# Cross attention's operand stacks: the way they are filled, the place of the far bias, and the order of transfers and projections

### What is the reference?

```python
q = (dst @ Wq.T).reshape(B, T_q, H, D_K)          # dst = layernorm(x)
k = (src @ Wk.T).reshape(B, T_k, H, D_K)          # src = ctx
v = (src @ Wv.T).reshape(B, T_k, H, D_K)
scores = jnp.einsum('bqhd,bkhd->bhqk', q, k)
scores = scores + rel_bias[:, rp_bucket][None]
scores = jnp.where(mask, scores, -1000000000.0)
attn = jax.nn.softmax(scores, axis=-1)
out = jnp.einsum('bhqk,bkhd->bqhd', attn, v).reshape(B, T_q, H * D_K)
x = x + out @ Wo.T
```

### What does the change do?

The stacks are filled by six SBUF-to-SBUF transfers straight from the parts, with a third buffer for the parts; `parts_dram` is not used in this stage. The bias of the farthest bucket is subtracted from the band table on the host side (`hot_tail`), and one value of three parts per head goes into three rows of the key stack. The rows of the query stacks that stood for it are set to one, by a memset of rows 96 to 127, on DVE for batch 0 and on POOL for the others. The value projection moves behind the first query projection, the identity load behind the first x load, the second and third band parts behind the first query stack. The input weights and the context lie in the space of `probs`.

```diff
-    wa = t("wa", [P, 3, DC, D])
+    probs = t("probs", [P, 2, HG, T])
+    wa = probs[:, 0].rearrange("p h n -> p (h n)")[:, 0:3 * DC * D].rearrange("p (w c d) -> p w c d", w=3, c=DC)
+    ctxl = probs[:, 1, 0:2].rearrange("p h n -> p (h n)").rearrange("p (c b n) -> p c b n", c=DC, b=B)
...
-    parts = [t(f"parts{a}", [P, 3, DC, T], BF16) for a in range(2)]
+    parts = [t(f"parts{a}", [P, 3, DC, T], BF16) for a in range(3)]
...
-    hot = early[0:BUCKETS, 64:64 + 2 * (512 + TT * TT)].bitcast(F32)
+    hot = early[0:BUCKETS, 64:64 + 2 * 513].bitcast(F32)
...
-    K, V = 0, 1
+    K, V = 0, 3
 
     def turn_of(b):
-        return 2 + 2 * b
+        return 1 if b == 0 else 2 + 2 * b
 
     def q_of(b):
-        return 3 + 2 * b
+        return 2 if b == 0 else 3 + 2 * b
...
         sp.dma_start(wa[:, 1], i["wa"][:, 1]).then_inc(wk_in.sem, 16)
+        sp.dma_start(flip[:], i["flip"]).then_inc(flip_in.sem, 16)
         sp.dma_start(wa[:, 2], i["wa"][:, 2]).then_inc(wv_in.sem, 16)
-        sp.dma_start(flip[:], i["flip"]).then_inc(flip_in.sem, 16)
         sp.dma_start(wao[:], i["wao"]).then_inc(wao_in.sem, 16)
...
     def begin_vector(dve):
 
+        dve.memset(q6[0][ROW_MASK:P], 1.0).then_inc(*row_ones.up())
         dve.wait_ge(*mask_in(0, 1))
...
-        def store(n):
+        def stack(n):
+
+
+            dst, placed, order = (k6, k_in, K_PARTS) if n == 0 else (q6[n - 1], q_in[n - 1], Q_PARTS)
             for s in range(3):
                 sp.wait_ge(*part_ready[s](0, n + 1))
-                b, o = (0, 0) if n == 0 else (n - 1, 1)
-                store_part(sp, parts_dram, b, o, s, parts[n % 2][:, s]).then_inc(stored.sem, 16)
-
-        def load(n):
-            sp.wait_ge(*stored(0, n + 1))
-            dst, placed = (k6, k_in) if n == 0 else (q6[n - 1], q_in[n - 1])
-            for slot, s in enumerate(K_PARTS if n == 0 else Q_PARTS):
-                sp.dma_start(dst[slot:STACK:len(Q_PARTS)].rearrange("p h n -> p (h n)"),
-                             parts_dram[max(n - 1, 0), min(n, 1), s]).then_inc(placed.sem, 16)
+                for slot in range(len(order)):
+                    if order[slot] == s:
+                        sp.dma_start(dst[slot:STACK:len(order)].rearrange("p (h x) n -> p h (x n)", x=2),
+                                     parts[n % 3][:, s].rearrange("p c n -> p (c n)")).then_inc(placed.sem, 16)
...
+        sp.wait_ge(*linear_ready(0, 4))
+        sp.dma_start(linear_dram.rearrange("s h n -> h s n"), linear).then_inc(tables_out.sem, 16)
         sp.wait_ge(*mask_ready(0, 1))
         for b in range(B):
             sp.dma_start(k6[ROW_MASK:ROW_MASK + 1, :, b * P:(b + 1) * P], spread(maskrow[b:b + 1], H)).then_inc(k_in.sem, 16)
-        sp.dma_start(k6[ROW_FAR:TAIL_ROWS + 2], spread(key_ones[:], H)).then_inc(k_in.sem, 16)
-        sp.wait_ge(*linear_ready(0, 4))
-        sp.dma_start(linear_dram.rearrange("s h n -> h s n"), linear).then_inc(tables_out.sem, 16)
+        sp.dma_start(k6[TAIL_ROWS:TAIL_ROWS + 2], spread(key_ones[:], H)).then_inc(k_in.sem, 16)
         sp.wait_ge(*far_spread(0, 1))
         sp.dma_start(far_dram, far_rows).then_inc(tables_out.sem, 16)
         sp.wait_ge(*tables_out(0, 1))
-        for b in range(B):
-            sp.dma_start(q6[b][ROW_MASK:TAIL_ROWS], far_dram.rearrange("h s n -> s h n")).then_inc(q_in[b].sem, 16)
         bias_band(0)
-        store(0)
-        load(0)
-        for b in range(B - 1):
-            if b < 2:
-                bias_band(b + 1)
-            store(1 + b)
-            load(1 + b)
+        sp.dma_start(k6[ROW_FAR:TAIL_ROWS], far_dram.rearrange("h s n -> s h n")).then_inc(k_in.sem, 16)
+        stack(0)
+        stack(1)
+        bias_band(1)
+        bias_band(2)
+        stack(2)
         send_shift(0)
-        store(B)
-        load(B)
-        for group in range(1, GROUPS):
+        stack(3)
+        send_shift(1)
+        stack(4)
+        for group in range(2, GROUPS):
             send_shift(group)
 
     def gpsimd(pool):
-        for b in range(B):
+        norm.root(pool, 0, 0, neghalf)
+        pool.wait_ge(*norm.rstd_ready(0, 1))
+        pool.memset(q6[1][ROW_MASK:P], 1.0).then_inc(*row_ones.up())
+        pool.wait_ge(*row_ones(0, 2))
+        for b in range(1, B):
             norm.root(pool, 0, b, neghalf)
+        pool.wait_ge(*norm.rstd_ready(0, B))
+        for b in range(2, B):
+            pool.memset(q6[b][ROW_MASK:P], 1.0).then_inc(*row_ones.up())
...
-                pe.wait_ge(*band_in(0, 3))
+                pe.wait_ge(*band_in(0, 1))
                 for u in range(HG):
                     maximum(0, u)
                 turn_max(0)
             pe.wait_ge(*xt_ready(0, b + 1))
+            if b == 1:
+                pe.wait_ge(*part_ready[0](0, 2))
+                pe.wait_ge(*rest_ready(0, 2))
+            project(pe, ps, bank_pair(q_of(b)), wa[:, 0], xnt[b % 2]).then_inc(*q_ps.up())
             if b == 0:
+                pe.wait_ge(*wv_in(0, 1))
                 pe.wait_ge(*part_ready[0](0, 1))
                 pe.wait_ge(*rest_ready(0, 1))
-            project(pe, ps, bank_pair(q_of(b)), wa[:, 0], xnt[b % 2]).then_inc(*q_ps.up())
+                tokens(pe, ps, bank_pair(V), wa[:, 2], ctxl.rearrange("p c b n -> p c (b n)")).then_inc(*v_ps.up())
...
-            if n >= 2:
-                act.wait_ge(*stored(0, n - 1))
-            act.activation(parts[n % 2][:, 0], ps[:, bank:bank + 2, :], ACT.Copy).then_inc(*part_ready[0].up())
+            if n == 3:
+                act.wait_ge(*k_in(0, 1))
+            if n == 4:
+                act.wait_ge(*q_in[0](0, 1))
+            act.activation(parts[n % 3][:, 0], ps[:, bank:bank + 2, :], ACT.Copy).then_inc(*part_ready[0].up())
...
+        remainder(1, q_ps, 1, bank_pair(q_of(0)))
         normalised(1)
-        for b in range(B - 1):
+        third_part(1)
+        for b in range(1, B - 1):
+            normalised(b + 1)
             remainder(1 + b, q_ps, b + 1, bank_pair(q_of(b)))
-            if b + 2 < B:
-                normalised(b + 2)
             third_part(1 + b)
...
+    hot_tail = np.zeros((BUCKETS, 513), f)
+    hot_tail[:, :512] = hot[:, :512]
+    hot_tail[BUCKETS - 1, :512] -= 1
+    hot_tail[BUCKETS - 1, 512] = 1
```

More of the change, by code:

```diff
@@ L308, in build @@
         linear_dram = nc.dram_tensor("linear_dram", (3, H, 512), BF16).ap()
-        far_dram = nc.dram_tensor("far_dram", (H, 4, T), BF16).ap()
+        far_dram = nc.dram_tensor("far_dram", (H, 3, T), BF16).ap()
         mask_dram = nc.dram_tensor("mask_dram", (B, T), BF16).ap()
@@ L634, in S @@
         return Signal(nc, outer, "tail_" + name, per_turn, size)
-    wa = t("wa", [P, 3, DC, D])
+    probs = t("probs", [P, 2, HG, T])
+    wa = probs[:, 0].rearrange("p h n -> p (h n)")[:, 0:3 * DC * D].rearrange("p (w c d) -> p w c d", w=3, c=DC)
+    ctxl = probs[:, 1, 0:2].rearrange("p h n -> p (h n)").rearrange("p (c b n) -> p c b n", c=DC, b=B)
     wao = t("wao", [P, NG // 2, D])
-    ctxl = t("ctxl", [P, DC, B, P])
     flip = t("flip", [P, P])
@@ L646, in tail_cross @@
     xnt = [t(f"xnt{a}", [P, DC, T]) for a in range(2)]
-    parts = [t(f"parts{a}", [P, 3, DC, T], BF16) for a in range(2)]
+    parts = [t(f"parts{a}", [P, 3, DC, T], BF16) for a in range(3)]
     rest = t("rest", [P, DC, T])
     v1 = t("v1", [P, B, H, 2 * DH])
-    probs = t("probs", [P, 2, HG, T])
     ot = t("ot", [P, 2, NG // 2, T])
@@ L659, in tail_cross @@
     maskrow = t("maskrow", [B, P], BF16)
-    key_ones = t("key_ones", [5, T], BF16)
+    key_ones = t("key_ones", [2, T], BF16)
     ones_b = t("ones_b", [B, 1])
@@ L667, in tail_cross @@
     relb = early[0:BUCKETS, 0:2 * H].bitcast(F32)
-    hot = early[0:BUCKETS, 64:64 + 2 * (512 + TT * TT)].bitcast(F32)
+    hot = early[0:BUCKETS, 64:64 + 2 * 513].bitcast(F32)
     linear = early[0:H, 2048:2048 + 3 * 512].rearrange("h (s n) -> h s n", s=3)
     linear_rest = early[0:H, 3584:3584 + 1024].bitcast(F32)
-    far_rows = early[0:H, 4608:4608 + 4 * T].rearrange("h (s n) -> h s n", s=4)
-    farb = early[0:H, 6656:6656 + 3 * TT].rearrange("h (s k) -> h s k", s=3)
-    farr = early[0:H, 6720:6720 + 2 * TT].bitcast(F32)
+    far_rows = early[0:H, 4608:4608 + 3 * T].rearrange("h (s n) -> h s n", s=3)
+    farb = early[0:H, 6656:6656 + 3]
+    farr = early[0:H, 6720:6720 + 2].bitcast(F32)
     at = tail_entries()
@@ L688, in tail_cross @@
     flag_ps = S("flag_ps", 1)
-    ones_ready = S("ones_ready", 5)
+    ones_ready = S("ones_ready", 4)
+    row_ones = S("row_ones", B)
     table_ps = S("table_ps", 1)
@@ L697, in tail_cross @@
     band_in = S("band_in", 3, 16)
-    k_in = S("k_in", 1, 16 * (6 + B + 1))
-    q_in = [S(f"q_in{b}", 1, 16 * 7) for b in range(B)]
+    k_in = S("k_in", 1, 16 * (6 + B + 2))
+    q_in = [S(f"q_in{b}", 1, 16 * 6) for b in range(B)]
     k_ps, v_ps, t_ps, q_ps = S("k_ps", 1), S("v_ps", 1), S("t_ps", B), S("q_ps", B)
@@ L705, in tail_cross @@
     rest_ready = S("rest_ready", B + 1)
-    stored = S("stored", B + 1, 16 * 3)
```

(62 more changed lines are left out.)

### What did one profiled run look like?

One profiled execution on the slowest core, in us unless ns is written; L12 is line 12 of the kernel. 1 busy time (PEld: TensorE's weight loads), 2 busy tenths in 40 slices (PEclk: granted clock), 3 DMA queues, 4 the chain that ended last, 5 costly groups with the idle time before them and its releaser, 6 DMA issues. The chain is left out here.

```text
span 1112.4 us, 11774 instructions
## 1 busy us (share of the span) xinstructions
PE 736.6 (66%) x3984; PEld 455.7 (41%) x3985; DVE 513.1 (46%) x1051; ACT 251.7 (23%) x333; POOL 141.4 (13%) x119
## 2 busy tenths in 40 slices
PE   5447998666767667622888878797351096969680
PEld 2124665344544445401433334343341065656450
DVE  4534886355469554672747466573630010110103
ACT  2302332041013410130341515234110031212110
POOL 1000000011022110320000000000405511111101
PEclk9867999788878788765896969889555599989795
DMA  8883000780003000035312213000032133333307
GB/s 174 211 225 87 3 3 4 292 285 0 1 1 113 0 0 0 0 128 128 87 29 59 58 29 86 0 1 0 1 123 100 64 105 120 103 115 105 122 1 245
DMA packets 59120, 89.10 MB, mean 80 GB/s; under 512 B 9015, under 2 KB 47015, under 8 KB 57698
## 3 DMA queue, kind: packets, MB, share of 16 engines
q1 hardware_dynamic: 53409, 79.85, 24.1%
q10 hardware_dynamic: 2592, 4.00, 1.3%
q0 software_dynamic: 3072, 4.67, 1.2%
HBM read 62.32 MB, written 29.74 MB: 83 GB/s over the span
## 5 line engine op out<-in xcount | busy, mean ns | idle before, releaser
L458 DVE TENSOR_REDUCE mx_sb<-ps 128x1 f32<-128x384 f32 (+3 forms) x176 | 109.1, 641 | 56.7 <-PE ps L1926 53.9
L389 PE MATMUL ps<-k6d_sb,q6d_sb 96*128 96x128 bf16 (+3 forms) x256 | 88.0, 383 | 64.7 <-DMA k6d_sb<-ones_sb 40.3
L443 ACT ACTIVATE probs_sb<-ps 128x1024 f32<-128x1024 f32 (+3 forms) x128 | 85.0, 703 | 171.5 <-PE ps L1930 171.0
L2190 PE MATMUL ps<-xt_sb,w_sb 128*128 128x128 f32 (+1 forms) x256 | 77.7, 465 | 9.5 <-issue 8.0
L288 PE MATMUL ps<-ident_sb,xn_sb 128*128 128x128 f32 x160 | 31.5, 369 | 77.4 <-DVE xn_sb L245 44.4
L2197 PE MATMUL ps<-w_sb,hid_sb 128*128 128x256 f32 x320 | 75.7, 399 | 0.9 <-ACT hid_sb L2235 0.9
L2235 ACT ACTIVATE hid_sb<-ps,b_sb 128x128 f32<-128x128 f32 (+1 forms) x64 | 33.7, 527 | 187.9 <-PE ps L2190 187.0
L2301 DVE COPY xt_sb<-ps 128x1024 f32<-128x1024 f32 x8 | 9.8, 1224 | 140.3 <-PE ps L2179 140.3
L389 PEld LDWEIGHTS ps<-k6d_sb,q6d_sb 96*128 96x128 bf16 x256 | 28.3, 111 | 110.9 <-DVE mx_sb L458 56.0
L410 PE MATMUL ps<-q6d_sb,k6d_sb 98*128 98x512 bf16 (+3 forms) x256 | 66.9, 322 | 7.6 <-ACT probs_sb L443 7.5
L2197 PEld LDWEIGHTS ps<-w_sb,hid_sb 128*128 128x128 f32 x320 | 63.9, 202 | 11.4 <-issue 1.7
(11 more groups left out here) (218 smaller groups left out, 1258.7 us busy)
## 6 DMA issues: line engine op xcount, KB each, us to landing
w_sb<-in_w SPq DMA_DIRECT2D x16, 1024.0 KB, 8.1
parts_dram<-parts_sb SPq DMA_DIRECT2D x39, 256.0 KB, 2.4
k6d_sb<-parts_dram SPq DMA_DIRECT2D x24, 256.0 KB, 4.0
q_sb<-parts_dram SPq DMA_DIRECT2D x18, 256.0 KB
q6d_sb<-parts_dram SPq DMA_DIRECT2D x18, 256.0 KB, 3.9
queues<-zeros_sb SPq DMA_DIRECT2D x1, 4352.0 KB, 26.1
x_sb<-queues SPq DMA_DIRECT2D x8, 544.0 KB, 8.6
returned<-zeros_sb SPq DMA_DIRECT2D x1, 4096.0 KB, 37.3
```

The lines of the kernel that those rows point to most:

```text
L389: m = pe.matmul(ps[:, bank, x * n:(x + 1) * n], q6[0:rows_max, h, qt * P:(qt + 1) * P], k6[0:rows_max, h, k0:k1], start=x == 0, stop=False ...
L443: act.activation(probs[:, u % 2, 2 * pair:2 * pair + 2, lo:T], ps[:, bank:bank + 2, lo:T], ACT.Exp, **factor(kt)).then_inc(*way.probs_read ...
L458: dve.tensor_reduce(mx[:, first:first + (len(items) - 1) * apart + 1:apart], ps[:, 4 + entry % 2, 0:len(items) * (k1 - k0)].rearrange("p ( ...
L2190: m = pe.matmul(ps[:, 2 + f % 2, 0:n], w1[:, a, c, f * P:(f + 1) * P], xt[:, a, c, 0:n], start=c == 0, stop=c == DC - 1)
```

### How fast was the old version?

| what | value |
| --- | --- |
| median of 3 runs | 1111.47 us (1110.21 to 1115.68) |
| profiled execution, its own time | 1114.49 us |
| profiled execution, span | 1112.4 us |
| mean granted TensorE clock | 0.802 of full speed |
| PE busy | 736.6 us (66%) |
| DVE busy | 513.1 us (46%) |
| ACT busy | 251.7 us (23%) |
| POOL busy | 141.4 us (13%) |
| DMA | 89.10 MB, mean 80 GB/s |

### What did the forecast say?

Transfers were taken to bound the cross attention up to its first scores. Stores 10 + turn through DRAM 9 - DVE/ACT chain 2 - memset 3 = 14 us, plus 3 us from bands: about 17 us, 1094 us (1083 to 1106).

### Faster or slower?

The edit cost 0.58% of the run time.

The change makes the kernel slower by a little: 1119.19 us (median of 13 runs, 1113.64 to 1123.61) against 1113.1 us for the kernel before (median of 13, 1108.97 to 1115.76). The ratio is 1.0058, with a 95% interval of 1.0043 to 1.0074. The profiled execution took 1123.61 us, with a span of 1121.6 us, so it lies at the upper end of the runs; the positions of its events are compared with the span of before, 1112.4 us, and sums of durations with the medians.

The account below looks back on a forecast made before the run.

Parts of the forecast that it names:

- what the transfers bring: Cross attention up to its first scores: 10 us for removed stores and 9 us for no turn through DRAM.
- What bounds the stretch: Cross attention up to its first scores: transfers bound it, DMA 91% busy at 229 GB/s between 35 and 63.5 us.
- Stores and the turn through DRAM: Ahead of the first scores: nine stores removed, 10 us; K stacks sent from SBUF, not stored and reloaded, some 9 us.
- the chain of DVE and ACT: Split of the last Q, ahead of the first scores: it then ends last and loses about 2 us of the gain.
- The way to a loss that the prediction named: Filling the stacks: SBUF transfers at a third of load rate, first scores near 95 us, 1121 us; slower had chance 0.06.
- Band parts off the path: Ahead of the first maximum: two band parts leave its path, 3 us gained.
- The memset on DVE: Ahead of the look at the mask: 8192 bf16 on 32 rows delay the branch 2 to 5 us, 3 in the sum.
- The step that failed: The POOL memsets on the query stacks: the prediction gives them no term in its sum.
- The sign: Cast of the mask in the kernel before: the prediction cites only its start at 2.14 us.

### Why was the prediction wrong, and where it held?

The prediction said 1094 us (1083 to 1106); the kernel took 1119.19 us, 0.58% slower than before. It held in what the transfers bring, by size, and failed in the memsets.

**The main cause.** The change sets rows of the query stacks to one by memset: one on DVE ahead of the branch and three on POOL. With these rows filled by transfers, and all else as changed, the kernel took 1091.23 us in place of 1119.19 us, or 1.6% less than before (1111.3 us on the same chip). By the ratios to the kernel before, the memsets cost 24.4 us (give or take 4 us), and the rest of the change gains about 18 us. The difference is the measured loss.

**What bounds the stretch.** The prediction said that transfers bound the cross attention up to its first scores, by 91% busy DMA and 229 GB/s. That was right for the kernel before. In the kernel after, transfers rest from 63.5 to 80 us at 1 GB/s, and DVE ends last. The prediction also took the start of the first scores for the start of all sixteen groups. They start 14.1 us later than before, but group 2 and all later ones 7.7 us later, since groups 1 and 2 waited for transfers before the change too.

**Stores and the turn through DRAM.** These were priced at 10 and 9 us, with 2 us lost again to the chain of DVE and ACT, 17 us in all. With the stacks through DRAM again and the ones by transfer, the kernel took 1110.4 us, against 1091.23 us from SBUF: 17.0 us by the ratios, give or take 4 us. The size of the sum held, but that it hit so well is partly luck. The prediction placed the whole gain ahead of the first scores, by removing nine stores there. The run through DRAM has just nine ahead of its first shift, and from SBUF the first scores start only 5.5 us sooner; the gain reaches 18.1 us at group 3. Through DRAM, PE waits 4.06 and 4.76 us for the shifts of groups 1 and 2; from SBUF it waits 0.34 us for that of group 2. The count was short too: the kernel before has twelve stores ahead of its first shift, the last three issued from 68.89 us and the shift at 79.71 us. How the 17 us split into stores, turn and chain was not tested.

**The way to a loss that the prediction named.** It was that transfers from SBUF run at a third of the rate, with first scores near 95 us and 1121 us in all. That lies close to the measured 1119.19 us by chance, since the slow transfers did not come: 256 KB from SBUF landed in 4.2 us at the median, against 4.0 us for the loads of 256 KB from DRAM that fill the key stacks of a later stage in the kernel before. Its own loads of this stage have no landing time in the profile.

**Band parts off the path.** The prediction gave 3 us for two transfers of the bias table that no longer stand ahead of the first maximum. This term has no support. All that the change does besides filling from SBUF and the memsets came to a ratio of 0.9991 (0.9979 to 1.0004), 1.0 us, not told apart from nothing: the first maximum came 3.5 us sooner, group 3 only 0.5 us.

**The memset on DVE.** It was expected to delay the branch by 2 to 5 us, and 3 us stood in the sum, between the price at the fp32 rate and half of it. The delay was at the upper end: the first product of the branch started at 12.89 us, against 7.90 us before, 5.0 us later. bf16 is no faster. By its row the memset of 8192 elements took 6.88 us, 0.84 ns each, like the 0.86 ns of fp32 (1.77 us for 2048), and its true time is longer still. With the same bytes set as 4096 fp32 elements it ended 4.26 us sooner, 1.04 ns for each element saved, and the first product started at 8.62 us. The Trainium skill, "VectorE: DVE Perf Modes", section "Zero memsets can be issued as uint32 (trn2)", says that a memset takes one cycle per element whatever the type. The runs agree on the part about the type: half as many elements took half the time (rows of 6.88 and 3.47 us), at the same number of bytes.

**The step that failed.** The prediction says nothing of the memsets on POOL: they stand in its sum at nothing, without a reason, as if an engine off the path cost nothing. But they hold DVE. Beside one memset of 6.92 us the four instructions of a normalisation took 8.06 us, beside two 14.85 us, in place of 1.38 us: 6.7 + 13.5 = 20.2 us, and PE waits for the normalised batch. With the 5.0 us of the memset on DVE that makes 25.2 us, against the 24.4 us measured. Moving the last two memsets to a time at which DVE runs other kinds of instruction took 13.2 us off by the ratios (1104.24 us), with the memsets as long as before. The other 11.2 us belong to the memset on DVE and the first one on POOL together; no run separates these two. With half as many elements in each memset the holds shrank to 3.3 and 6.5 us and the kernel took 1105.63 us.

That POOL's memset does the holding is shown by these runs. Why it does is not measured; the Trainium skill, "SBUF — State Buffer", section "Who interferes with whom", tells it as a rule: DVE and GpSimd share one pair of ports into SBUF, an exclusive lock that whoever starts first keeps for the whole instruction, and DVE wants it for copies, casts and scalar operations in a two-port mode, while two inputs in SBUF collide only with GpSimd instructions that read. The traces agree on the kinds: the scalar operation and the cast were held; maxima and a transpose from PSUM, and a product of two SBUF tensors beside a memset, which reads nothing, were not. A short reciprocal was not held either. Who started first they cannot settle: the first hold has DVE's row from 21.25 us and POOL's from 21.27 us, and POOL's rows are rough.

**The sign was there to be read.** A row of the kernel before has it: the cast of the mask, 4x512 elements, took 1.67 us from 2.14 us on. POOL then had a memset of 128x2048 under way, and the cast ended 0.28 us behind it:

```profile
1.73 1.80 POOL L757 MEMSET v_sb<- 128x2048 f32 x1
```

In the kernel after, with no memset of POOL beside it, the same cast took 0.41 us. The prediction used the start of the cast and not its length.

### What carries over to other kernels?

Before a memset or another long instruction is put on POOL as free work, look at what DVE does at that time: fp32 scalar operations and casts from SBUF to SBUF wait until it ends, and if two POOL instructions stand back to back, until both have ended. When the same instruction has two lengths in a trace, look for what runs beside the long one; and price a memset by the elements of each row, not by its bytes or by the number of rows that are of use: for four useful rows, 8192 elements were set here on each of 32. Take its time from what starts behind it, as its own row can be too short. What it is worth to replace a store, a wait and a load by one transfer from SBUF to SBUF has to be read at the point from which the delay stays constant, and not at the first wait: here it was 5.5 us at the first scores and 18.1 us three groups later, because small transfers stand in the same queue behind the large ones.

### What did the runs show of the hardware?

- One scalar operation of DVE stayed held across two memsets of POOL that followed each other: POOL ran from 61.96 to 68.88 us and from 68.82 us on (such spans are rough), and the first of the four instructions of the group that starts at 62.01 us took 13.88 us, the others 0.40 us each. DVE did not get in between.
- A memset goes by the elements of a row, whatever the type. On POOL it took 0.84 to 0.89 ns for each (6.92 us for 8192 of bf16, 3.51 and 3.66 us for 4096 of fp32), and two in a row start 6.86 us apart. On DVE the rows say 0.84 to 0.86 ns (6.88 us for 8192, 3.47 us for 4096, 1.77 us for 2048), but between a kernel with 8192 and one with 4096 elements the end of the memset moved by 4.26 us, 1.04 ns for each. Through a fp32 view the same bytes take half the time.
- Transfers of 256 KB from SBUF to SBUF, into 16 rows of a stack, landed in 4.2 us at the median. Loads of 256 KB from DRAM landed in 4.0 us in the kernel before, for the key stacks of a later stage.
